# Token weights in a transfer of their own, whole-tile products in the feed-forward part, more empty matmuls and a new order of work

**Trace summary.** One profiled execution on the slowest core, in us unless ns is written; L12 is line 12 of the kernel. 1 busy time (PEld: TensorE's weight loads), 2 busy tenths in 40 slices (PEclk: granted clock), 3 DMA queues, 4 the chain that ended last, 5 costly groups with the idle time before them and its releaser, 6 DMA issues. The chain is left out here.

```text
span 163.6 us, 3838 instructions; the slowest of 8 cores (157.8 to 163.6 us)
## 1 busy us (share of the span) xinstructions
PE 145.1 (89%) x1210; PEld 100.0 (61%) x1210; DVE 124.2 (76%) x348; ACT 104.3 (64%) x266; POOL 97.0 (59%) x174
## 2 busy tenths in 40 slices
PE   7898899899999998798575999979999995999970
PEld 2375899899888795676262357636653661657550
DVE  0028678999999999796999199699969999646342
ACT  3021266457797749879996699875857655578640
POOL 5044589769457526616501136797996586299770
PEclk9999999999999999999998799999999999999996
DMA  4999999533604644042544000000100000300003
GB/s 99 190 290 233 229 285 388 212 74 82 140 4 97 148 101 92 2 101 51 117 102 88 1 1 4 0 0 2 22 2 0 6 0 0 95 0 4 0 0 95
DMA packets 8008, 13.74 MB, mean 84 GB/s; under 512 B 2131, under 2 KB 6219, under 8 KB 7733
## 3 DMA queue, kind: packets, MB, share of 16 engines
q1 hardware_dynamic: 7877, 13.30, 31.7%
q10 hardware_dynamic: 112, 0.20, 0.7%
HBM read 7.85 MB, written 0.78 MB: 53 GB/s over the span
## 5 line engine op out<-in xcount | busy, mean ns | idle before, releaser
L557 POOL TENSOR_TENSOR inner_lo<-inner,inner_hi 128x254 f16<-128x254 f32 x36 | 24.6, 708 | 15.2 <-ACT inner_hi L872 15.2
L1675 PE MATMUL psum<-z2T,w_hi 128*128 128x508 f16 x108 | 30.2, 388 | 2.0 <-DVE inner L1348 1.9
L1348 DVE SCALAR_TENSOR_TENSOR inner<-psum,inner_scale,silu 128x254 f32<-128x254 f32 x36 | 15.3, 475 | 12.5 <-ACT silu L859 12.4
L1675 PE MATMUL psum<-z2T,w_lo 128*128 128x508 f16 (+1 forms) x54 | 19.5, 391 | 2.5 <-DMA zd<-z2T 2.5
L544 POOL TENSOR_TENSOR res<-res,pair 127x384 f32<-127x384 f32 x17 | 17.8, 1048 | 2.3 <-ACT pair L849 1.7
L1675 PE MATMUL psum<-w_hi,inner_hi 128*127 128x192 f16 x72 | 18.1, 251 | 0.5 <-POOL inner_lo L557 0.5
L1675 PEld LDWEIGHTS psum<-z2T,w_hi 128*128 128x128 f16 x108 | 9.6, 98 | 14.3 <-issue 3.6
L872 ACT ACTIVATE inner_hi<-inner 128x254 f16<-128x254 f32 x36 | 13.4, 410 | 7.0 <-PE psum L1675 4.0
L1675 PE MATMUL psum<-w_hi,inner_lo 128*127 128x192 f16 x72 | 17.7, 246 | 0.0
L1675 PE MATMUL psum<-w_lo,inner_hi 128*127 128x192 f16 x72 | 17.7, 246 | 0.0
L859 ACT ACTIVATE silu<-psum,power 128x508 f32<-128x508 f32 x18 | 12.1, 683 | 8.2 <-PE psum L1675 8.1
(11 more groups left out here) (153 smaller groups left out, 396.4 us busy)
## 6 DMA issues: line engine op xcount, KB each, us to landing
q_a<-q_pair SPq DMA_DIRECT2D x32, 95.2 KB, 2.2
w_raw<-in_w SPq DMA_DIRECT2D x2, 1152.0 KB, 20.4
frames<-in_x SPq DMA_DIRECT2D x4, 386.0 KB, 13.5
q_b<-q_lows SPq DMA_DIRECT2D x16, 95.2 KB, 2.2
xT<-in_x_t SPq DMA_DIRECT2D x3, 392.0 KB
w_raw<-in_w SPq DMA_DIRECT2D x1, 864.0 KB, 17.3
head_params<-in_head_pack SPq DMA_DIRECT2D x1, 609.0 KB, 10.9
attn_params<-in_attn_pack SPq DMA_DIRECT2D x1, 428.0 KB, 12.3
```

Of the source, the lines that this page charges most:

```text
L557: pool.tensor_tensor(inner_lo[:, half_, part], inner[:, half_, part], inner_hi[:, half_, part], ALU.subtract).then_inc(s["inner_lo_done"], 1)
L1348: dve.scalar_tensor_tensor(inner[:, half_, part], h_bank(n, 1)[:, part], inner_scale[:], silu[:, half_, part], ALU.mult, ALU.mult).then_in ...
L1675: return pe.matmul(out_, lhsT, rhs, start=start, stop=stop)
```

**Timings so far.**

| what | before |
|---|---|
| time, median of 2 runs | 166.36 us (165.5 to 167.23) |
| the profiled execution's own time | 165.45 us |
| its span, slowest core (others 157.8 to 162.8) | 163.6 us |
| TensorE matmuls busy | 145.1 us, 89% |
| VectorE, ScalarE, GpSimd busy | 124.2, 104.3, 97.0 us |
| silu of a whole tile on ScalarE, 128x508, mean of one | 683 ns |

**Reference program.**

```python
# x: (64, 256, 192); per item, 127 windows of 4 tokens at stride 2
A = tanh(x @ W_w.T + W_b + b)
scores = A @ V_w.T + V_b                      # one score a token
w = softmax(scores[:, idx], axis=-1)          # idx: (127, 4)
h = einsum('bpl,bplt->bpt', w, x[:, idx]) @ P_w.T + P_b

z1 = layernorm(h)
lat = z1 @ basis_w.T                          # rank 64
M = core / 12 + (head_residual - mean(head_residual, 0))   # 12 heads
p = softmax(einsum('bnr,hrs,bms->bhnm', lat, M, lat) / 8)
h = h + p @ heads_of(z1 @ value_w.T + value_b)

z2 = layernorm(h)
g = sigmoid(z2 @ gate_weight.T); choose 2 of 4 groups, then 2 of 8 experts; normalise to cw
y = sum_e cw[e] * ((silu(z2 @ w1[e].T) * (z2 @ w3[e].T)) @ w2[e].T)
shared = (silu(z2 @ sw1.T) * (z2 @ sw3.T)) @ sw2.T
out = h + y + shared                          # (64, 127, 192)
```

**Modification.**

- The token weights, 98 partitions of 384 values, are loaded by a first transfer of their own (`tok_w`); the rest of `tok_params` comes second. The first token layer waits for the weights alone.
- The product of a feed-forward tile, its fp16 copy and its remainder are each one operation of 508 columns, for all tiles but the last, which keeps two pieces. The waits on their semaphores follow.
- The three early runs of empty matmuls go from 4, 2 and 7 to 5, 3 and 8. Later ones move (one of four and one of one go, one of two comes); the one before the last tile goes from 4 to 1.
- Token scores are written into the middle of a wider tile, `win_s`, cleared by a memset on GpSimd; ScalarE's window exponentials read them there and not in PSUM. A path that shifts scores by DMA is written out but not taken, since `ON_PE` is 8.
- All PSUM banks are dealt anew, and the steps of all five queues have a new order. The token layers, for one, come earlier: that of item 7 stands before the first queries. The diff shows parts of the new order on SyncE and TensorE; VectorE, ScalarE and GpSimd are reordered to match.

```diff
 RING = 3
+ON_PE = 8
...
-    "h1": (1, 5, 0, 4, 1, 5, 2, 6, 3, 7, 5, 6, 4, 6, 1, 5, 7, 4),
...
+    "h1": (1, 4, 0, 7, 1, 5, 5, 3, 2, 0, 5, 1, 4, 1, 5, 0, 3, 4),
...
-        tok_params = sb("tok_params", [128, 3 * D + 1 + EYE])
-        w_tok_s = tok_params[:, 0:2 * D].rearrange("p (t d) -> p t d", t=2)
-        v_tok_s = tok_params[:, 2 * D:3 * D]
-        vb_s = tok_params[:, 3 * D:3 * D + 1]
-        wide_eye = tok_params[:, 3 * D + 1:3 * D + 1 + EYE]
+        w_tok = sb("w_tok", [128, 2 * D])
+        w_tok_s = w_tok[:].rearrange("p (t d) -> p t d", t=2)
+        tok_params = sb("tok_params", [128, D + 1 + EYE])
+        v_tok_s = tok_params[:, 0:D]
+        vb_s = tok_params[:, D:D + 1]
+        wide_eye = tok_params[:, D + 1:D + 1 + EYE]
         eye_s = wide_eye[:, 1:129]
         shift_back = wide_eye[:, 0:128]
...
+
+        def parts(n):
+
+            if n < NE * NG - 1:
+                return (slice(0, GW),)
+            return (slice(0, HALF), slice(HALF, GW))
+
         pair = sb("pair", [P, 2, 2, D])
...
+            def shift_scores(n):
+
+                sp.wait_ge(s["score_done"], n + 1)
+                sp.dma_start(win_s[1:128, n, 0:2], win_s[0:127, n, 2:4]).then_inc(s[f"shift_in{n}"], 16)
+                sp.dma_start(win_s[0:127, n, 4:6], win_s[1:128, n, 2:4]).then_inc(s[f"shift_in{n}"], 16)
+
...
+            def load_token_weights():
+
+                sp.dma_start(w_tok[0:KT + 2, :], tok_w).then_inc(s["tok_weights"], 16)
+
...
 
+            load_token_weights()
             load_params()
             load_tokens(1, 1)
             load_frames(0, 2)
...
             spread_max(1)
             spread_hi(2)
+            spread_lo(2)
+            spread_max(2)
+            gather_amax()
             spread_hi(3)
-            spread_lo(2)
+            spread_amax()
             spread_lo(3)
-            spread_max(2)
             spread_hi(4)
+            spread_max(3)
             spread_lo(4)
-            spread_max(3)
-            gather_amax()
             spread_max(4)
-            spread_amax()
             spread_hi(5)
             spread_lo(5)
             spread_max(5)
             spread_hi(6)
+            spread_lo(6)
+            spread_max(6)
             spread_hi(7)
-            spread_lo(6)
+            spread_lo(7)
             copy_last_block(0)
-            spread_lo(7)
-            spread_max(6)
             spread_max(7)
             copy_last_block(1)
...
             def inner_los(n):
 
-
                 half_ = n % 2
-
-                for m in range(2):
-                    pool.wait_ge(s["inner_hi_done"], 2 * n + m + 1)
+                for m, part in enumerate(parts(n)):
+                    pool.wait_ge(s["inner_hi_done"], n + m + 1)
                     if n >= 2 and m == 0:
-
                         pool.wait_ge(s["y_psum"], n - 1)
-                    part = slice(m * HALF, (m + 1) * HALF)
                     pool.tensor_tensor(inner_lo[:, half_, part], inner[:, half_, part], inner_hi[:, half_, part],
                                        ALU.subtract).then_inc(s["inner_lo_done"], 1)
 
...
                 half_ = n % 2
                 act.wait_ge(s["h1_psum"], n + 1)
                 if n >= 2:
-                    act.wait_ge(s["inner_done"], 2 * (n - 1))
+                    act.wait_ge(s["inner_done"], n - 1)
                 act.activation(silu[:, half_, :], h_bank(n, 0), ACT.Silu,
                                scale=power[:, W1:W1 + 1]).then_inc(s["silu_done"], 1)
 
             def inner_his(n):
 
                 half_ = n % 2
-
-                for m in range(2):
-                    act.wait_ge(s["inner_done"], 2 * n + m + 1)
-
+                for m, part in enumerate(parts(n)):
+                    act.wait_ge(s["inner_done"], n + m + 1)
                     if n >= 2 and m == 0:
                         act.wait_ge(s["y_psum"], n - 1)
-                    part = slice(m * HALF, (m + 1) * HALF)
                     act.activation(inner_hi[:, half_, part], inner[:, half_, part],
                                    ACT.Copy).then_inc(s["inner_hi_done"], 1)
 
...
                                          vb_s.unsqueeze(1).to_broadcast([128, 4, 1])))
+                    dve.wait_ge(s["consts"], 1)
                 dve.wait_ge(s["tok_weighed"], n + 1)
-                dve.tensor_reduce(score[:, n, :], tok_act[:, n % 2, :, :], AX.X, ALU.add
+                dve.tensor_reduce(win_s[:, n, 2:4], tok_act[:, n % 2, :, :], AX.X, ALU.add
                                   ).then_inc(s["score_done"], 1)
 
             def window_max(n):
 
-                dve.wait_ge(s["win_psum"], n + 1)
-                dve.tensor_reduce(win_top[:, n, :], strided(win_ps(n)[:, 0:1], [[2, 2]], [[1, PL]]), AX.X, ALU.max,
+                if n < ON_PE:
+                    dve.wait_ge(s["win_psum"], n + 1)
+                    scores_of = win_ps(n)
+                else:
+                    dve.wait_ge(s[f"shift_in{n}"], 32)
+                    scores_of = win_s[:, n, :]
+                dve.tensor_reduce(win_top[:, n, :], strided(scores_of[:, 0:1], [[2, 2]], [[1, PL]]), AX.X, ALU.max,
                                   negate=True).then_inc(s["win_max_done"], 1)
 
             def window_recip(n):
 
                 if n == 0:
-                    dve.wait_ge(s["consts"], 4)
+                    dve.wait_ge(s["consts"], 5)
                 dve.wait_ge(s["h_psum"], n + 1)
                 dve.reciprocal(win_r[:, n, :], h_ps(n)[:, D:DZ]).then_inc(s["win_r_done"], 1)
 
...
-                    dve.wait_ge(s["inner_lo_done"], 2 * (n - 1))
-                for m in range(2):
-                    part = slice(m * HALF, (m + 1) * HALF)
+                    dve.wait_ge(s["inner_lo_done"], n - 1)
+                for part in parts(n):
                     dve.scalar_tensor_tensor(inner[:, half_, part], h_bank(n, 1)[:, part], inner_scale[:],
                                              silu[:, half_, part], ALU.mult, ALU.mult).then_inc(s["inner_done"], 1)
 
...
-                        pe.wait_ge(s["tok_params"], 16)
+                        pe.wait_ge(s["tok_weights"], 16)
                     pe.wait_ge(s[f"xT_in{TOKENS_WITH[n]}"], 16)
                 for tile, k in enumerate((KT, KT + 2)):
                     last = mm(tok_ps(n)[:, c * D:(c + 1) * D], xT[0:k, n, tile, c * 128:(c + 1) * 128],
...
                 pe.wait_ge(s["score_done"], n + 1)
                 if n == 0:
                     pe.wait_ge(s["tok_params"], 16)
-                mm(win_ps(n)[:, 0:2], shift_back, score[:, n, :])
-                mm(win_ps(n)[:, 2:4], eye_s, score[:, n, :])
-                mm(win_ps(n)[:, 4:6], shift_on, score[:, n, :]).then_inc(s["win_psum"], 1)
+                mm(win_ps(n)[:, 0:2], shift_back, win_s[:, n, 2:4])
+                mm(win_ps(n)[:, 2:4], eye_s, win_s[:, n, 2:4])
+                mm(win_ps(n)[:, 4:6], shift_on, win_s[:, n, 2:4]).then_inc(s["win_psum"], 1)
 
             def turn_amax(*free):
 
...
 
...
                 for b in range(TB):
-                    if b % 2 == 0:
-                        pe.wait_ge(s["inner_lo_done"], 2 * n + 1 + b // 2)
+                    if b == 0:
+                        pe.wait_ge(s["inner_lo_done"], n + 1)
+                    if b == 2 and len(parts(n)) == 2:
+                        pe.wait_ge(s["inner_lo_done"], n + 2)
                     y = y_ps(n, b)
                     cols = slice(b * P, (b + 1) * P)
...
             token_layer(1, 0)
             token_layer(0, 1)
             token_layer(1, 1)
-            hold_clock(4, 2)
+            hold_clock(5, 2)
             window_scores(0)
-            hold_clock(2, 2)
+            hold_clock(3, 2)
             window_scores(1)
-            hold_clock(7, 2)
+            hold_clock(8, 2)
             pool_frames(0, ("win_exp", 1))
             token_layer(0, 2)
             pooled_layer(0, ("pooledT_copied", 1))
...
             turn_amax(("win_exp", 2))
             pool_frames(1)
             token_layer(0, 3, ("h_copied", 1))
+            pooled_layer(1, ("pooledT_copied", 2))
+            spread_amax()
+            window_scores(2)
             token_layer(1, 3)
-            window_scores(2)
-            spread_amax()
-            pooled_layer(1, ("pooledT_copied", 2))
-            token_layer(0, 4)
+            token_layer(0, 4, ("h_copied", 2))
             token_layer(1, 4)
+            token_layer(0, 5, ("attn_scaled", 1))
+            token_layer(1, 5)
+            first_transposes(0)
+            token_layer(0, 6)
+            token_layer(1, 6)
+            value_layer(0, ("z1T_copied", 1))
+            latent_layer(0, ("win_exp", 3))
+            token_layer(0, 7)
             window_scores(3)
-            token_layer(0, 5, ("win_exp", 3))
-            first_transposes(0, ("h_copied", 2))
-            pool_frames(2, ("attn_scaled", 1))
-            value_layer(0, ("z1T_copied", 1))
-            latent_layer(0, ("win_exp", 4))
+            window_scores(4)
```

(243 more changed lines are left out.)

701 lines of the change are left out of this document (264 added, 437 removed), and 6 rows, old and new, of the table BANK.

**Forecast.** TensorE was taken as the limit in most of the feed-forward part; 0.3 us from the token weights and 1.7 us net from the order, about 2 us less in sum, gave 164.4 us, range 160.8 to 168.3.

**After the run.** Slower: a run takes 2.2% more time than it did.

| what | before | after |
|---|---|---|
| time, median | 165.67 us (164.91 to 167.23, 10 runs) | 170.02 us (168.05 to 171.97, 11 runs) |
| ratio to the kernel before | 1 | 1.0218, 95% interval 1.017 to 1.0267 |
| the profiled execution's own time | 165.45 us | 169.74 us |
| its span, slowest core | 163.6 us | 167.9 us |
| TensorE busy in that span, and idle | 145.1 and 18.5 us | 149.5 and 18.4 us |

The kernel became about 2.2% slower, some 3.6 us. The last row of the table is a first lead: on the slowest core TensorE did not idle more than before, it was busy 4.4 us longer with the same real matmuls. It does not hold for every core: on core 0 of the same execution TensorE idled 3.1 us more than on core 0 before (18.7 for 15.7 us).

The account below looks back on a forecast made before the run.

Parts of the forecast that it names:

- the token weights in a transfer of their own: At the start: a smaller weight transfer lets the first token layer, which had waited 0.5 us, gain 0.3 us.
- the added empty matmuls: Three more empty matmuls on TensorE, said to fill waits or cost a few tenths of a us.
- what whole-tile operations save: Feed-forward part: one fixed cost less per tile, 2.7, 4 and 2.3 us on VectorE, GpSimd and ScalarE; none limits there.
- the later start of the copy and the remainder: Feed-forward tiles: copy and remainder start an estimated 0.4 us later per tile, hidden by the tiles in flight.
- the term for the order: New order of work: recovers a quarter to a half of about 8 us, less new waits; 1.7 us net gain.
- the 8 us of waits and lowered clock: TensorE's waits of 2.5, 1.9 and 1.9 us, plus about 1.8 us from a 0.91 clock between 80 and 100 us.
- The strongest way to the other side: Attention stage: new banks and queues make fresh 2 to 3 us waits and low clock, 169.5 us; over 2% slower 0.15.

**Why the prediction was wrong.**

The forecast was 164.4 us, a gain of about 2 us; the kernel took 170.02 us against 165.67, 2.2% more. The main cause is the new order of work. With products in two pieces as before, the kernel in the new order took 1.0379 times the time of the kernel before (1.0309 to 1.0449), and the same early changes and two pieces in the old order 0.9985. Whole tiles alone in the old order took 1.0088, everything but the order 1.0142 (1.0042 to 1.0242, four executions), and the whole change 1.0218. So the order costs 3.9 points with two pieces and some 0.8 to 1.3 on top of whole tiles; no run with the new order, mended or not, came down to the kernel before.

The order acts in two ways. First, TensorE waits more: from 20 to 40 us, at the full clock, it idled 2.2 us on core 0 where it had idled 0.5, and at about 70 us one wait takes up to 3 us. Over its whole span this core idled 18.7 us for 15.7 and ended 4.1 us later, at nearly the same mean clock (0.987 and 0.989). Over all undisturbed executions the cores with a mean granted clock of 0.98 to 0.99 end at 165.0 us, against 160.8 before, so this part does not need a lower clock. Whole tiles have a share in it: alone, in the old order, they gave 162.3 us. Second, behind the two places the granted clock falls on some of the eight cores: to 0.50 for up to 10 us after the idle pieces at 24 to 30 us, which is new, and to a mean of 0.86 over 68 to 80 us on seven cores, which takes the place of a low clock that the kernel before had from 68 to 100 us. On the slowest core of the profiled execution the clock makes the whole difference: TensorE idled as much as before (18.4 for 18.5 us) and was busy 4.4 us longer.

With six empty matmuls in the first place and one transfer issued earlier for the second, and nothing else, the ratio went from 1.0218 to 1.0077. That shows what the two places are worth to the slowest core. It doesn't show that the clock was all: the mean clock rose from 0.975 to 0.992, above the 0.982 of the kernel before, and at a like clock the cores still end at 164.4 us.

Point by point:

- The forecast counted a gain of 0.3 us for the token weights in a transfer of their own and held the added empty matmuls for nearly free. The runs allow both: with only these early parts in the kernel before, the time was 0.9985 times that of before (0.995 to 1.0021).
- It put what whole-tile operations save at 2.7, 4 and 2.3 us over 17 tiles on VectorE, GpSimd and ScalarE. Per tile they save 0.21, 0.24 and 0.19 us, which is 3.5, 4.1 and 3.3 us; the sizes were nearly right, and it was right that none of this shortens the kernel, since TensorE was the limit.
- It held the later start of the copy and the remainder, 0.4 us a tile, for hidden by the tiles in flight. That was wrong in the order for which it was argued: whole tiles alone in the kernel before cost 0.9% (0.41 to 1.34), about 1.5 us. Where TensorE already waited for a product, the waits grew, from 1.9 to 2.4 us for the product and from 0.5 to 1.1 for its remainder. In the new order two pieces in their place gave no gain (170.71 us for 170.02).
- The step that failed most is the term for the order, 1.7 us of net gain, taken as a quarter to a half of the 8 us of waits and lowered clock, less something for new waits. The waits that it counted did shrink, and from 80 to 100 us the clock on the slowest core rose from 0.91 to 1.00. But new waits and stretches of low clock were left to take back only a part of this, and they took more than all of it: with whole tiles in both, the new order made a loss of 0.8 to 1.3 points (1.0218 for 1.0142 or 1.0088), some 1.3 to 2.2 us, where 1.7 us of gain stood in the sum. The rows before the change hold the old waits alone; they say nothing about the new ones, and a share of the old waits is no measure of them.
- The strongest way to the other side had been given as fresh waits of 2 to 3 us in the attention stage with another stretch at the low clock, 169.5 us. The time came within about half a microsecond of it, but only half for its reason. A wait of up to 3 us and new stretches of low clock did come. The waits, however, were not for a VectorE and a ScalarE that are nearly full: the longest was for a transfer that stood behind others in the SyncE queue, and those ahead of the early fall were pieces of 0.8 us and less. So the closeness of the number is in part luck. It was also given too small a chance, 0.15 for over 2% slower, where the order and the banks were new on every engine.

On the first of the two falls the Trainium skill bears, in its page "TensorE: Matmul & The Clock Gate", section "A second HAM failure mode: psum-queue depth-cycling" (HAM is its name for what sets the granted clock). Of another kernel it says that "the PE micro-idles between MM groups frequently enough that HAM oscillates". The trace agrees in part: on cores 1, 2 and 5 idle pieces of 0.8 us and less stand ahead of a granted clock of 0.50, but cores 0, 3 and 4 idled as long from 24 to 30 us (about 1.0 us in all) and kept the full clock.

What makes the cores of the kernel with the empty matmuls and the earlier transfer 3.6 us later than before at a like clock (164.4 for 160.8 us) is shown only in part: whole tiles alone made them 1.5 us later in the old order, and the rest stays open. VectorE gets 1.7 us less done between 20 and 30 us under the new order, which may be a part, but this was not tested. Open is also why some cores fall and others don't.

**What to carry to other kernels.**

When an order of work is made anew, read it for what each queue has to issue in a burst: one small transfer that TensorE needs, standing behind four that nobody needs yet, cost 1.3 us of waiting and a stretch of low clock after it. A kernel on eight cores takes the time of its slowest core, so of two falls of the clock the mending of one may show little: the empty matmuls alone left the ratio at 1.0241, the moved transfer alone at 1.0169, both together at 1.0077. Look at each core's clock by stretch, and compare cores that fell with cores that did not, and also cores of the two kernels at a like clock: only the last shows here that most of a core's lateness does not come from a lower clock. Making two operations into one saves its fixed cost and delays the first half; try it with an order made for it, and apart from it: here it cost 0.9% alone, and nothing was gained by undoing it in the new order.

**What the runs showed of the hardware that was not expected.**

- On the same program the granted clock fell on some cores and not on others, with nearly the same waits ahead: in one execution of the changed kernel cores 1, 2 and 5 ran some 10 us at 0.50 between 28 and 40 us, cores 6 and 7 some 3 us, cores 0, 3 and 4 not at all. The first three ended 2.7 us later than the last three (a mean of 167.4 us against 164.7).
- TensorE's busy share hides it: the core with the clock at 0.50 shows 5.00 of 5.00 us busy from 30 to 35 us, with matmuls that take 421 ns where a core at the full clock takes 286.
- The issue of a transfer between SBUF tiles took SyncE about 0.6 us, whether it moved 95 KB (four in 2.42 us) or 6 KB (0.68 us), so that the seven transfers of one item hold the queue for more than 4 us.
